# Each block of the first context attention takes all key chunks for four heads, then for the other four

**Trace summary.** How to read it: one execution, slowest core, us unless ns; L and a number is a source line. 1 busy time by engine, 2 the same in 40 slices (tenths; PEclk the granted TensorE clock), 3 DMA queues, 4 the chain that set the end, 5 groups by cost and what they waited for, 6 DMA issues and landing times. The chain is left out here.

```text
span 1966.7 us, 36428 instructions
## 1 busy us (share of the span) xinstructions
PE 1899.7 (97%) x14341; PEld 963.7 (49%) x14341; DVE 1512.5 (77%) x2805; ACT 1373.9 (70%) x2483; POOL 135.3 (7%) x115
## 2 busy tenths in 40 slices
PE   5999999999999999999999999999999999999997
PEld 2556544444444444444444444444444445777755
DVE  6878999999999999999999982234688865444334
ACT  5964688888888888888888888432588864444321
POOL 2850000000000000000000000000800000000000
PEclk8999999999999999999999999999899999999999
DMA  6210000000000000000000000232220000000010
GB/s 184 88 52 1 1 1 1 2 1 2 1 1 2 2 1 2 2 1 1 2 1 1 1 1 2 73 112 67 31 44 4 1 1 0 1 1 1 17 30 30
DMA packets 28021, 37.87 MB, mean 19 GB/s; under 512 B 7247, under 2 KB 21679, under 8 KB 27598
## 3 DMA queue, kind: packets, MB, share of 16 engines
q1 hardware_dynamic: 26670, 33.48, 6.2%
q10 hardware_dynamic: 1184, 2.10, 0.3%
HBM read 29.61 MB, written 0.65 MB: 15 GB/s over the span
## 5 line engine op out<-in xcount | busy, mean ns | idle before, releaser
L1166 DVE TENSOR_REDUCE sb_max_partial<-ps_max_ps 128x1 f32<-128x512 f32 (+1 forms) x1664 | 975.5, 661 | 35.1 <-PE ps_max_ps L895 34.6
L1148 ACT ACTIVATE sb_probs<-ps_score_ps 128x512 f32<-128x512 f32 (+1 forms) x1592 | 852.9, 597 | 108.7 <-PE ps_score_ps L1065 62.0
L1065 PE MATMUL ps_score_ps<-sb_q_stack,sb_key_stack 64*128 64x512 f32 x1561 | 566.7, 446 | 4.4 <-ACT sb_probs L1148 3.5
L895 PE MATMUL ps_max_ps<-sb_key_stack,sb_q_stack 64*128 64x512 f32 (+1 forms) x1560 | 555.7, 437 | 0.0
L1038 PE MATMUL ps_acc_ps<-sb_probs,sb_val_ones 128*32 128x256 f32 x6528 | 463.5, 387 | 0.2 <-ACT sb_probs L1148 0.2
L1065 PEld LDWEIGHTS ps_score_ps<-sb_q_stack,sb_key_stack 64*128 64x128 f32 x1561 | 265.0, 183 | 313.7 <-ACT sb_probs L1148 250.6
L895 PEld LDWEIGHTS ps_max_ps<-sb_key_stack,sb_q_stack 64*128 64x128 f32 x1560 | 265.0, 184 | 9.7 <-DVE sb_max_partial L1166 7.5
L1038 PEld LDWEIGHTS ps_acc_ps<-sb_probs,sb_val_ones 128*32 128x32 f32 x6528 | 157.0, 108 | 206.0 <-issue 132.3
L1869 DVE TENSOR_REDUCE sb_s_max_partial<-ps_s_ps 128x1 f32<-128x512 f32 x256 | 157.4, 682 | 27.8 <-PE ps_s_ps L1715 27.8
L1856 ACT ACTIVATE sb_s_probs<-ps_s_ps 128x512 f32<-128x512 f32 x256 | 141.0, 596 | 32.7 <-PE ps_s_ps L1743 24.1
L2103 DVE TENSOR_SCALAR_CACHE_REDUCE sb_x_scores<-ps_x_score_ps 128x1024 f32<-128x1024 f32 (+1 forms) x56 | 62.0, 1110 | 69.3 <-PE ps_x_score_ps L2090 69.3
(11 more groups left out here) (336 smaller groups left out, 1876.3 us busy)
## 6 DMA issues: line engine op xcount, KB each, us to landing
sb_val<-c_rows SPq DMA_DIRECT2D x16, 512.0 KB, 3.7
sb_e_gate_rows<-e_gate_dram SPq DMA_DIRECT2D x15, 512.0 KB, 4.0
sb_e_w<-L_ffn_rW SPq DMA_DIRECT2D x30, 128.0 KB, 2.1
sb_e_w<-L_ffn_W_T SPq DMA_DIRECT2D x24, 128.0 KB, 2.1
sb_ctx_T<-ctx_T SPq DMA_DIRECT2D x1, 1664.0 KB, 8.2
sb_ctx_T<-ctx_T ACTq DMA_DIRECT2D x1, 1538.0 KB, 9.3
sb_key_stack<-sb_key_halves SPq DMA_DIRECT2D x24, 64.0 KB, 2.1
sb_s_key_stack<-sb_s_highs SPq DMA_DIRECT2D x28, 32.0 KB
```

The lines of the kernel that those rows point to most:

```text
L895: nc.tensor.matmul(bank((blk, u))[:, 0:n], queries, keys, start=True, stop=True).then_inc(tile_ready, 1)
L1065: nc.tensor.matmul(score_bank(blk, e), keys, queries, start=True, stop=True).then_inc(score_ready, 1)
L1148: nc.scalar.activation(probs[0:n, c % 3, j * HALF:(j + 1) * HALF], score_bank(blk, e)[0:n, :], ACT.Exp).then_inc(exp_done, 1)
L1166: nc.vector.tensor_reduce(partial[:, blk % 2, h, r:r + 1], bank((blk, u))[:, 0:RANGES[r][1]], AX.X, ALU.max).then_inc(tile_used, 1)
```

**Old kernel.**

- time, median of 3 runs: 1968.11 us (1967.75 to 1969.2)
- the profiled execution: its time, its span: 1968.36 us, 1966.7 us
- busy in the span: PE, DVE, ACT: 1899.7, 1512.5, 1373.9 us
- first weighing exponential to last: 216.6 to 1234.3 us
- TensorE's granted clock, mean: 0.987

**Task.**

```python
c = ctx                                   # (6404, 128), keys and values
qh = (q @ w_q).reshape(B, L, 16, 8)...    # L = 1024
k, v = c @ w_kv[:, :8], c @ w_kv[:, 8:]
attn_prob = softmax(qh @ k.T / sqrt(8))   # per head, over 6404 keys
out = (attn_prob @ v) -> (B, L, 128) @ w_concat
```

**Change tried.** Each block now takes steps 0 to 50 for heads A over all chunks, then 51 to 101 for heads B. `weigh` works on one chunk and one half: four matmuls of 128 columns instead of 256, and 102 times a block instead of 51. The probabilities have six buffers of half a chunk (`BUFS` = 6), the same bytes. Shift A of the next block is turned at step 57, shift B of a block at its own step 6; only that of the last block is still turned ahead of its block. Tiles are spread over all 102 steps. The last block alternates by chunk, not by half, between two copies of the queries. The four transposing jobs that were held back to the border before block 0 go in with the others. The merge reads the heads in another order.

```diff
-            probs = k.sb("probs", [P, 3, BLK], F32, tmp)
+            probs = k.sb("probs", [P, BUFS, HALF], F32, tmp)
...
-            TURN_AT, LAST_AT, FIRST_TURN, LOWERED_AT = 28, NCH - 1, 66, 12
+
+
+
+            TURN_A, TURN_B, FIRST_TURN, LOWERED_AT = 57, 6, 66, 24
             first = [(0, u) for u in range(FIRST_TURN + 1)] + [(0, "A")] + [(0, u) for u in range(FIRST_TURN + 1, TILES)]
 
 
-            def border(b):
-                return [(b + 1, 0)] if b + 1 < NB else [], [(b, "B")]
-
             items_at = []
-            job_at = {}
             for b in range(NB):
-                todo = list(range(1, TILES)) if b + 1 < NB else []
-                count = len(todo)
-                for c in range(NCH):
-                    now = ([], [])
-                    if todo and c < LAST_AT:
-                        for j in range(2):
-                            n = (count * (2 * c + j + 1)) // (2 * LAST_AT) - (count * (2 * c + j)) // (2 * LAST_AT)
-                            now[j].extend((b + 1, u) for u in todo[:n])
-                            del todo[:n]
-                        if c == TURN_AT:
-                            now[1].append((b + 1, "A"))
-                    if late_jobs and c in (12, 38):
-                        job_at[b * NCH + c] = late_jobs[0]
-                        now[1].append(("job", late_jobs.pop(0)))
-                    if c == NCH - 1 and b + 1 < NB:
-                        now[1].extend(border(b + 1)[0] + border(b + 1)[1])
-                    items_at.append(now)
-            order = first + border(0)[0] + border(0)[1] + [x for now in items_at for half in now for x in half]
+                now = [[] for _ in range(EXPS)]
+                if b + 1 < NB:
+                    over = EXPS if b + 2 < NB else EXPS - 4
+                    for u in range(TILES):
+                        now[u * over // TILES].append((b + 1, u))
+                    now[TURN_A].append((b + 1, "A"))
+                    now[TURN_B].append((b, "B"))
+                items_at.append(now)
+            items_at[NB - 2][EXPS - 1].append((NB - 1, "B"))
+            order = first + [x for now in items_at for some in now for x in some]
             place = {x: i for i, x in enumerate(order)}
...
-                if blk == NB - 1 and half == "B":
-                    to = q_first[TERMS:TERMS + 2, cols]
-                else:
-                    to = q_stack[lo:lo + 2, blk // 2, cols]
-                copy(to, bank((blk, half))[0:2, :]).then_inc(shift_ready[half], 1)
+                if blk == NB - 1:
+                    copy(q_first[TERMS:TERMS + 2, cols], bank((blk, half))[0:2, :])
+                copy(q_stack[lo:lo + 2, blk // 2, cols], bank((blk, half))[0:2, :]).then_inc(shift_ready[half], 1)
 
             def lower_queries(act):
 
                 act.wait_ge(tile_used, TILES)
-                nc.scalar.copy(q_first[0:HALF_P, HALF:BLK], q_stack[rows(NB - 1), NT - 1, HALF:BLK].bitcast(F32))
+                nc.scalar.copy(q_first[0:HALF_P, :], q_stack[rows(NB - 1), NT - 1, :].bitcast(F32))
...
-            def weigh(pe, blk, v):
-
-                if v == 0 and blk > 0:
+            def weigh(pe, blk, e):
+
+                j, v = divmod(e, NCH)
+                if e == 0 and blk > 0:
                     pe.wait_ge(acc_used, blk)
-                pe.wait_ge(exp_done, blk * EXPS + JOBS * (v + 1))
-
+                n = blk * EXPS + e
+                pe.wait_ge(exp_done, n + 1)
                 for q in range(4):
-                    ins = nc.tensor.matmul(acc_ps[32 * q:32 * q + 32, 0:QUART], k.val_ones[:, v, :],
-                                           probs[:, v % 3, q * QUART:(q + 1) * QUART], start=(v == 0), stop=(v == NCH - 1))
+                    ins = nc.tensor.matmul(acc_ps[32 * q:32 * q + 32, j * P:(j + 1) * P], k.val_ones[:, v, :],
+                                           probs[:, n % BUFS, q * P:(q + 1) * P], start=(v == 0), stop=(v == NCH - 1))
                 ins.then_inc(pv_done, 1)
...
-                c, j = divmod(e, JOBS)
+                j, c = divmod(e, NCH)
                 if c == 0:
                     pe.wait_ge(shift_ready["AB"[j]], blk + 1)
+                if e == 0 and blk == NB - 1:
+                    pe.wait_ge(shift_ready["B"], NB)
                 if blk < NB - 1 or e < 3:
                     if not (blk == 0 and e < 3):
                         pe.wait_ge(exp_done, blk * EXPS + e - 2)
                 elif e >= LAST_BANKS:
                     pe.wait_ge(exp_done, blk * EXPS + e - LAST_BANKS + 1)
-                if blk == NB - 1 and j == 1:
-                    keys, queries = k.key_stack[0:HALF_P, c * P:(c + 1) * P], q_first[0:HALF_P, HALF:BLK]
+                if blk == NB - 1 and c % 2 == 1:
+                    keys, queries = k.key_stack[0:HALF_P, c * P:(c + 1) * P], q_first[0:HALF_P, j * HALF:(j + 1) * HALF]
                 else:
                     keys = k.key_stack[rows(blk), c * P:(c + 1) * P]
                     queries = q_stack[rows(blk), blk // 2, j * HALF:(j + 1) * HALF]
...
-                    dst = fin_merged[:].rearrange("p (a q s e) -> p a s q e", a=2, q=4, s=2)[:, a]
+                    dst = fin_merged[:].rearrange("p (a s q e) -> p a s q e", a=2, q=4, s=2)[:, a]
                     ins = nc.vector.tensor_tensor(dst, sums[:, 2 * a:2 * a + 2, :, 0:HD],
...
                 for e in range(EXPS):
                     score(pe, blk, e)
-                    items = items_at[blk * NCH + e // JOBS][e % JOBS]
-                    for item in items:
-                        if item[1] != "B":
+                    for item in items_at[blk][e]:
+                        if item != (NB - 1, "B"):
                             issue(pe, item)
-                    of = e // 6 * 3
-                    if e == 0 and blk > 0:
-                        weigh(pe, blk - 1, NCH - 1)
-                    elif blk == NB - 1:
-                        if e % 4 == 3 and e > 4:
-                            weigh(pe, blk, e // JOBS - 3)
-                            weigh(pe, blk, e // JOBS - 2)
-                    elif e % 6 == 2 and of > 0:
-                        weigh(pe, blk, of - 2)
-                        weigh(pe, blk, of - 1)
-                    elif e % 6 == 5:
-                        weigh(pe, blk, of)
+                    if blk == NB - 1:
+                        if e == 2:
+                            some = (-2, -1)
+                        elif e % 4 == 3 and e > 4:
+                            some = range(e - 7, e - 3)
+                        else:
+                            some = ()
+                    elif e % 6 == 2:
+                        some = range(e - 6, e - 2) if blk + e > 2 else ()
+                    else:
+                        some = (e - 5, e - 4) if e % 6 == 5 else ()
+                    for of in some:
+                        weigh(pe, blk - (of < 0), of % EXPS)
...
-                if blk == NB - 1:
-                    weigh(pe, blk, NCH - 3)
-                weigh(pe, blk, NCH - 2)
-                if blk + 1 < NB:
-                    issue(pe, (blk + 1, "B"))
+                if blk == NB - 2:
+                    weigh(pe, blk, EXPS - 4)
+                    weigh(pe, blk, EXPS - 3)
+                    issue(pe, (NB - 1, "B"))
 
             def take_acc(act, blk):
-                act.wait_ge(pv_done, (blk + 1) * NCH)
+                act.wait_ge(pv_done, (blk + 1) * EXPS)
                 nc.scalar.copy(gathered[:, blk, :], acc_ps[:, 0:QUART]).then_inc(acc_used, 1)
 
             def exponentiate(act, blk):
-                for c in range(NCH):
-                    n = P if c < NCH - 1 else TAIL
-                    if not (blk == 0 and c < 3):
-                        act.wait_ge(pv_done, blk * NCH + c - 2)
-                    for j in range(JOBS):
-                        e = c * JOBS + j
-                        act.wait_ge(score_ready, blk * EXPS + e + 1)
-                        nc.scalar.activation(probs[0:n, c % 3, j * HALF:(j + 1) * HALF], score_bank(blk, e)[0:n, :],
-                                             ACT.Exp).then_inc(exp_done, 1)
-                        if e == 0 and blk > 0:
-                            take_acc(act, blk - 1)
-                    if blk == 1 and c == LOWERED_AT:
+                for e in range(EXPS):
+                    n = blk * EXPS + e
+                    m = P if e % NCH < NCH - 1 else TAIL
+                    if n >= BUFS:
+                        act.wait_ge(pv_done, n - BUFS + 1)
+                    act.wait_ge(score_ready, n + 1)
+                    nc.scalar.activation(probs[0:m, n % BUFS, :], score_bank(blk, e)[0:m, :], ACT.Exp).then_inc(exp_done, 1)
+                    if e == 1 and blk > 0:
+                        take_acc(act, blk - 1)
+                    if e == TURN_B and blk + 1 < NB:
+                        take_shift(act, nc.scalar.copy, blk, "B")
+                    if blk == 1 and e == LOWERED_AT:
```

(74 more changed lines are left out.)

**Outcome.** The kernel now needs 1.0% more time.

| | before | after |
|---|---|---|
| time, median | 1968.11 us (1967.75 to 1969.2) | 1988.12 us (1985.48 to 1990.18) |
| ratio after / before | | 1.010 (1.0082 to 1.0117) |
| the profiled execution: its time, its span | 1968.36, 1966.7 us | 1987.78, 1986.1 us |
| mean of blocks 1 to 13, first exponential to first exponential | 63.97 us | 64.84 us |
| block 14; last block to its last exponential | 63.97; 58.4 us | 68.81; 65.75 us |

What follows compares the result with a forecast made beforehand. The prediction took VectorE as the nearest bound, about 62.1 us a block, and removed waits at borders: 1968.1 - 14 (14 borders) - 1.5 (block 0) + 1.5 (half chunks) gives 1954 us, range 1944 to 1984.

Steps and rivals of the forecast that it cites:

- freeing the probabilities a little sooner: Probability buffers: weighing by half chunks frees them a little sooner; no size of its own was given.
- VectorE is the nearest bound: Fifteen blocks that also take the next block's maxima: VectorE's floor about 62.1 us, a block lasting 63.7 us.
- At about 1.0 us each that is 14 us: Borders between blocks: PE's wait for the last half of the shift falls away at 14 borders, saving 14 us.
- 1.5 us more: Ahead of block 0: the same hole falls away there too, saving about 1.5 us.
- The one ahead of the last block stays: Border ahead of the last block: the hole there remains, so nothing is gained.
- PE pays nothing: Weighing on PE: if columns set the price, a half chunk costs 0.215 us and doubled matmuls add nothing.
- 1 to 2 us for the half chunks: Weighing on PE: 0.01 to 0.02 us more per half chunk, mostly absorbed by spare time, loses 1 to 2 us.
- The rival that was named: Weighing on PE: loads don't hide, adding 84 us, half absorbed; about 1985 us; slower by over 0.2% given 0.26.

**Why the prediction was wrong.**

The time was forecast at 1954 us and came to 1988.12; that the kernel gets faster was wrong.

**The main cause is a second wait ahead of each exponential, in an order that costs time, and no term of the sum stood for it.** The kernel goes through 16 blocks of 102 steps; a step is one score matmul, one exponential on ScalarE and, in all blocks but the last, about one tile: a 128x512 product of the next block, whose row maxima VectorE takes. Behind every third step PE weighs, in turn two chunks of keys and one (now four half chunks and two). In the changed kernel each exponential waits for its score and for a free buffer, by two instructions; before, every second one waited for the score alone. The wait for the score now stands apart, and the exponential behind a large weighing group starts 0.596 instead of 0.535 us behind the start of its score. This lies on a loop of PE and ScalarE that closes every six steps, 3.66 instead of 3.60 us. With nothing but the two waits written the other way round the changed kernel took 1975.04 us, 13.1 of the 20.0 us less, of which the profiles show 10.7 in blocks 0 to 14; the kernel before with one needless wait more took 1978.09 us, 10.1 more. So about 10 to 11 us are the waits. The diff showed this: the wait for the buffer moved from once a chunk to once an exponential. I read it only as freeing the probabilities a little sooner and never asked what a second wait costs.

By the two profiled executions the 19.4 us more lie as follows: 3.0 less ahead of the first exponential, 3.2 more in block 0, 11.4 in blocks 1 to 13, 4.8 in block 14, 7.3 in the last block and 4.3 less behind it.

**"VectorE is the nearest bound", with a floor of 62.1 us a block: half right.** A full reduction starts 0.598 us after the last, so six take 3.59 us, against 3.60 for the loop of PE and ScalarE. Two bounds stood within 0.01 us of each other. By the starts the floor is 61.4 us with the small operations on the maxima, and a block lasts 63.97 us; the 63.7 of the forecast is the first block's. A busy VectorE (54.59 of 55.40 us) did not show that it set the pace, and the prediction treated PE's waits for exponentials as spare time, where they were links of the loop.

**"At about 1.0 us each that is 14 us", at 14 borders: the hole closed, the gain did not arrive.** The hole came from the shift of the softmax, the negated maxima that PE transposes (a turn) and ScalarE copies, one half for heads A and one for heads B; before, half B was turned between two blocks. VectorE's waits at the border, 1.14 us, are gone in the changed kernel. With the waits turned round a block took 64.08 us against 63.97, so nothing was left of them. VectorE's starts show where they went: 0.35 us to the turn of shift B, which now stops it inside the block, and 0.8 us behind short tiles. A short tile, of 260 columns, saves VectorE about 0.26 us. My reading is that before, this was used to catch up with PE, and now VectorE has caught up already and waits, as the loop gives six tiles in 3.6 us whatever VectorE could take; no run tested that by itself. With the waits turned round and ScalarE's copy of the finished sums moved into its idle time the kernel took 1976.02 us and a block 64.09 us, no gain: there VectorE took ten tiles without a pause, so the first steps of a block are VectorE's. With the copy of shift B moved two exponentials later as well, a block took 64.33 us. Neither move gave back any of the hole.

**"1.5 us more" ahead of block 0: no gain.** The first exponential comes at 213.6 instead of 216.6 us, and block 0 takes 66.9 instead of 63.7. Part of that goes with a half clock from 214.0 to 220.9 us. A stretch of half clock, 3.4 or 6.8 us long, began within 5 us behind the first exponential in the profiles of all five kernels with the changed order, and in none of the three with the old order; how much of the 3.2 us it costs was not isolated.

**"The one ahead of the last block stays": it grew.** Block 14 takes 68.28 us with the waits turned round, 4.3 more than before. From its last exponential to the next block's first it is 2.8 us, instead of 2.12 before; at the other borders it is now 0.49. There both halves of the shift must be there, and half B is copied twice. The last six steps of block 14 take 2.3 us more than those of an ordinary block, and the other 1.9 us are spread over the block, whose 104 tiles stand in 98 steps instead of 102. With 1.4 us from blocks 1 to 13 this is most of the 7.0 us that remain over before; that split is worked out from profiles, and no run isolated it.

**"PE pays nothing", 1 to 2 us for the half chunks: right in mechanism, slightly small.** Groups of four and of two half chunks took 1.08 and 0.64 us, where two chunks and one had taken 1.07 and 0.64. The kernel before with weighing by half chunks took 1972.50 us, 4.5 more than before; its blocks account for 2.0.

**The rival that was named** (weight loads that don't hide, a half chunk at 0.27 us, 84 us more on PE, half of it absorbed, 15 us less at the borders) was put at 1985 us, near the measured time, and is still wrong. Its own terms give 1968.1 + 42 - 15, about 1995 us. And a half chunk did not come to 0.27 us: four of them take 1.08 us, of which about 0.2 belongs to the group, so 0.22 each. A near figure does not bear out its mechanism.

What stays open is the fall of the clock in the last block, 17 us at 1.2 GHz in the one profile of the changed kernel, whose last block was 7.3 us longer. With matmuls put into the 1.3 us hole ahead of it the clock stayed up in the profiled execution and the kernel took 1984.91 us, in a range that overlaps that of the changed kernel; with the hole open, but the waits turned round, it stayed up too.

**What to carry to other kernels.**

Where an instruction waits for two things, look which wait it carries itself and which stands apart, and let the one that comes last be carried: here 0.06 us on a loop that closes once in six exponentials made 10 to 11 us. Before crediting the removal of a hole, work out the period of each loop of engines, not only the busy time of each: with two bounds at 3.59 and 3.60 us for the same six steps, taking 1.14 us of waits from one gave nothing. If a diff moves a wait from once a pair to once each, price it.

**What the runs showed of the hardware.**

- Of two waits ahead of one ScalarE instruction, the one that stands apart is recorded for 17 ns, and in the step read here the instruction behind it started 61 ns after the start of that record; written the other way round the delay from score to exponential was 0.535 instead of 0.596 us.
- Four matmuls on four groups of 32 columns, with 128 moving columns each instead of 256 and a weight load before each, lost almost nothing that a group shows: 1.08 us for four half chunks, 1.07 for two whole. The Trainium skill, page "TensorE: Matmul & The Clock Gate", section "Measured speedup vs the span model", puts the issue of one more tile of a pack at about 4 ns. The starts in these traces lie 6 to 7 ns apart, so the measurement is a little above the page.
- The granted clock was at half for 17 us while PE was recorded busy 16.82 of 17.00 us, from 1193.7 us on in the profile of the changed kernel, 2 us behind a hole of 1.3 us. In the profile of the kernel with the waits turned round, with the same hole, it stayed at full (1.00). Whoever compares two profiles of such kernels should take out such stretches first.
